# One block swept a layer at a time, saves moved ahead of signs, and late tallies moved up, in a fused four-layer graph kernel

## The chip, the cores and the metric

The kernel runs on one core of a Trainium2 chip. The metric is the device time of one execution in microseconds (us). The engines named below are TensorE (PE, matmuls; its weight loads are listed apart as PEld), VectorE (DVE), ScalarE (ACT), GpSimd (POOL) and SyncE (SP), which issues nearly all the DMAs. Each engine works through its own list of instructions in order, and the engines meet at semaphores.

## The reference

Node features `x` (4096 x 64) pass through four pre-normalised residual layers that share one 4096 x 4096 adjacency matrix `adj` (float32, 64 MB, about 0.1% of it nonzero besides the diagonal).

```python
h = relu(layernorm(x));  x = x + (1 - 0.1*h - 0.01*sum(h * (adj @ h), axis=1, keepdims=True))   # layer 0
h = relu(layernorm(x));  x = x + (adj @ h) @ weight                                              # layer 1
h = relu(layernorm(x));  x = x + adj @ (h @ W) + b                                               # layer 2
h = relu(layernorm(x));  x = x + gnn(h, adj, adj)                                                # layer 3
return x
```

Layer 3 takes the diagonal off `adj`, forms `(A > 0) @ h` and `(A < 0) @ h`, a two-valued attention whose softmax needs the number of positive and of negative entries of each row, `A @ hw`, and two GRU cells. In the text H0 is the normalised input of layer 0, H1 that of layer 1, H2 that of layer 2. In this kernel layer 1's input is made without layer 0's `sum` term, a correction that is added to `x` afterwards, so `adj @ H0` and `adj @ H1` can be formed from the same read of `adj`.

## The kernel before

**Tiling.** `adj` is cut into 8 blocks of 512 rows, and each block into 4 units of 8 chunks: a unit is 128 x 8 x 512 float32, 2 MB. There are three passes over `adj`, and so 96 uses of units, numbered n = 0 to 95 (32 to a pass). Units live in a ring of 6 slots in on-chip memory. SyncE loads them in a fixed order; the load that goes into a slot first waits until the slot's former unit is done with: used by TensorE (`used`), counted by VectorE (`tallied`), and signed by ScalarE (`signed`) (lines 274 to 280). At the end of a pass the last six units stay, and the next pass starts with them, going backwards over the blocks.

**Pass 0** takes the blocks in the order 0 to 7. For most blocks TensorE multiplies H1 and H0 side by side, a stationary operand of 128 columns (`wide_sweep`, L367, one bank of sums, 64 matmul instructions a block). For the two blocks of `PUT_OFF` (2 and 5) it sweeps H1 alone, 64 columns, even chunks into one half of the bank's partitions and odd chunks into the other (`sweep`, L355); their layer 0 is left to pass 1. **Pass 1** takes blocks 7 to 0: layer 2 with 64 columns (L406), and for the put-off blocks H0 and H2 side by side (L367). **Pass 2** is layer 3.

**Saves and tails.** When a block's sums are complete, ScalarE copies them out of the bank (`save`, L609). TensorE sweeps the first unit of the next block, and then does the small matmuls of the finished block (`tail12`, L324 or L327), which wait for the copy (`acc_saved`). VectorE follows with the residual and the next normalisation (`tail1` in pass 0, `tail2` in pass 1), in whose middle ScalarE takes a square root (`deviations`, L581).

**Tallies and signs.** Each unit is read two more times in pass 0 or 1. VectorE adds up which entries are above zero (`tally_unit`, L788 and L790, two halves a unit, plus folding at a block's end). ScalarE sums the signs (`signs`, L604, two ACTIVATEs a unit), so that the kernel can tell whether there is any negative entry. VectorE's tallies of the two blocks in `LATE` (5 and 4) are put off to pass 1 and stand there between the `tail2`s; ScalarE's signs of all blocks stand in pass 0.

**The start.** x is normalised in groups of 8 chunks: VectorE's statistics (L756 to L768), ScalarE's root (L586), VectorE's scales (L772, L774), ScalarE's 8 ACTIVATEs that write the rows (L593). `NORMS` sets the order of the eight groups (layer, unit). TensorE's first block is wide, so its first matmul needs rows of layer 1, and so two groups of rows before it.

Of the kernel before, what the change touches and what calls it, by code (L numbers as in the profile page):

```python
# [15 lines left out]
P = 128  # L16
# [24 lines left out]
WEIGHTS = (("w1i", P, D), ("iw2", P, D), ("w1s", P, D), ("w2s", P, D), ("we1", P, EV), ("we2", P, EV), ("b2", P, D), ("b_in", P, D),  # L41
# [39 lines left out]
def gnn_stack(nc, x, at, weights, biases, out):  # L81
# [15 lines left out]

    def tallies_until(n):
        return sum(m <= n for m in tally_uses)

    with ExitStack() as ctx:
# [10 lines left out]
        NOTE, REST = 0, 7  # L112
# [25 lines left out]
        w1i_sb, iw2_sb, w1s_sb, w2s_sb, we1_sb, we2_sb, b2_sb, b_in_sb, dN, whid_sb, gbias_sb, wg_sb, a2_sb, wn_sb = (  # L138
# [29 lines left out]
        x_loaded = [sem(f"x_loaded{i}") for i in range(2)]  # L168
        part_loaded = [sem(f"part_loaded{i}") for i in range(FIRST_PARTS)]
# [86 lines left out]
        @block.sync  # L256
        def _(sp):
            sp.dma_start(X[:, 0:8, :], x[:, 0:8, :]).then_inc(x_loaded[0], 16)
            n_part = UC // FIRST_PARTS
            for k in range(FIRST_PARTS):  # L260
                cs = slice(k * n_part, (k + 1) * n_part)
                sp.dma_start(ring[:, slot_of[(0, 0, 0)], cs, :], at[0, 0, :, cs, :]).then_inc(part_loaded[k], 16)
                if k == 0:
                    sp.dma_start(X[:, 8:RT, :], x[:, 8:RT, :]).then_inc(x_loaded[1], 16)
            for i, (n, slot, before) in enumerate(loads):
                p, b, u, _ = uses[n]
                if n == 0:
# [12 lines left out]
                sp.dma_start(ring[:, slot, :, :], at[b, u]).then_inc(unit_loaded[slot], 16)  # L280
# [33 lines left out]
        def _(pe):  # L314
            def tail12(p, i):


                b = blocks[p][i]
                pe.wait_ge(acc_saved, p * NB + i + 1)
                pe.wait_ge(tail_taken, p * NB + i)  # L320
                for it in range(IT):
                    cols = slice(it * P, (it + 1) * P)
                    if (b in PUT_OFF) == (p == 0):
# [35 lines left out]
            def wide_sweep(bank, k, n, first, last):  # L359

                _, _, u, slot = uses[n]
                for q in range(UC):
                    if n == 0 and q % (UC // FIRST_PARTS) == 0:
                        pe.wait_ge(part_loaded[q // (UC // FIRST_PARTS)], 16)
                    if n < UN:
                        pe.wait_ge(h1_ready, u * UC + q + 1)
                    ins = pe.matmul(PS[:, bank, :], H_buf[:, u * UC + q, (0, D)[k - 1]:(2 * D, 3 * D)[k - 1]], ring[:, slot, q, :],  # L367
                                    start=first and q == 0, stop=last and q == UC - 1)
                return ins

            def pass0():
                for n in range(PER):
                    _, b, u, _ = uses[n]
                    if n > 0:
                        wait_unit(pe, n)
                    if b >= 2 and u == 0:
# [201 lines left out]
        def _(act):  # L578
# [18 lines left out]
            def signs(n):  # L597
                wait_unit(act, n)
                if n == 0:
                    for k in range(FIRST_PARTS):  # L600
                        act.wait_ge(part_loaded[k], 16)
                for h in range(2):
                    act.drain()
                    nc.scalar.activation(pos[:, 0:4, :], ring[:, uses[n][3], h * 4:h * 4 + 4, :], ACT.Sign,  # L604
                                         accum_out=sgn_col[:, 2 * n + h:2 * n + h + 1]).then_inc(signed, 1)
# [94 lines left out]
            for first in (0, 1, 2, 4, 6, 7):  # L700
                both = range(first, first + 2 if first in (2, 4) else first + 1)
                for n in both:
                    group_deviations(n)
                for n in both:
                    group_rows(n)
            for n in range(PER):
                b, u = divmod(n, UN)
                if b > 0 and u == 0:
                    save(0, b - 1)
                signs(n)  # L710
# [12 lines left out]
        def _(dve):  # L723
# [24 lines left out]
            def group_squares(n):  # L748
# [3 lines left out]
                if layer == 0:  # L752
                    dve.wait_ge(x_loaded[0 if u == 0 else 1], 16)
# [23 lines left out]
            def tally_unit(n):  # L777
# [3 lines left out]
                if n == 0:  # L781
                    for k in range(FIRST_PARTS):
                        dve.wait_ge(part_loaded[k], 16)
# [302 lines left out]
            for first in (0, 1, 2, 4, 6, 7):  # L1086
                both = range(first, first + 2 if first in (2, 4) else first + 1)
                for n in both:
                    group_squares(n)
                for n in both:  # L1090
                    group_scales(n)
# [73 lines left out]
```

## Time and profile before

| | us |
|---|---|
| device time, median of three runs (604.26, 605.57, 752.52) | 605.57 |
| device time of the profiled execution | 605.66 |
| its span, first to last instruction | 603.5 |
| TensorE busy | 567.5 |
| VectorE busy | 394.6 |
| ScalarE busy | 221.9 |

The span is the stretch that all rows count in; the device time has 2.2 us more around it. A busy figure is a union of an engine's instructions. Matmuls overlap in the pipeline, so the mean duration of one (about 600 ns) is more than the distance from one to the next. Each float32 matmul of the program is two instructions in the rows.

### The profile page before, as it was taken

To read this page: it belongs to the slowest core of one execution; us is meant where nothing else is said; L and a number is where in the kernel's file an instruction comes from. 1 tells how busy PE (TensorE), PEld (TensorE's weight loads), DVE (VectorE), ACT (ScalarE), POOL (GpSimd) and SP (SyncE) were. 2 spreads that over 40 slices of the span, in tenths; PEclk is the share of its full clock that TensorE was granted. 3 is DMA by queue.
4 is the path that set the end of the run, shared out by engine and by line. 5 is a ranking of instruction groups with operands and counts; after the bars stand their busy time and mean duration, and the time that the engine had idled before them with its cause. 6 is when DMAs were issued, how large, how long until landed. Compare 5 with 4: busy or idle time off the path is not lost.

```text
span 603.5 us, 6483 instructions
## 1 busy us (share of the span) xinstructions
PE 567.5 (94%) x2282; PEld 250.0 (41%) x2282; DVE 394.6 (65%) x778; ACT 221.9 (37%) x348; POOL 19.8 (3%) x46
## 2 busy tenths in 40 slices
PE   0899999999999999999979999999999999999982
PEld 0344434444344443344325433445445445444530
DVE  5699999970579652466983034647676876867673
ACT  5999569494993810000000000033132221313222
POOL 0000000000000000000000000000010201011000
PEclk9999999999999999999979999999999999999987
DMA  8999897989993009999489995488898989886000
GB/s 331 427 364 409 336 385 293 380 344 376 371 430 160 1 1 370 428 429 419 160 310 429 428 430 219 167 305 343 312 340 314 346 319 343 329 296 264 1 9 9
DMA packets 13526, 179.97 MB, mean 298 GB/s; under 512 B 1584, under 2 KB 1712, under 8 KB 2864
## 3 DMA queue, kind: packets, MB, share of 16 engines
q1 hardware_dynamic: 13104, 178.45, 74.9%
q0 software_dynamic: 384, 1.05, 0.5%
q8 instruction: 20, 0.33, 0.2%
q14 instruction: 18, 0.15, 0.1%
HBM read 178.44 MB, written 1.05 MB: 297 GB/s over the span
## 4 chain that ended last, share of the span: by engine, by line
PE 75%; DVE 15%; ACT 5%; DMA 2%; issue 1%; DVEq 1%; POOL 0%; ACTq 0%; SPq 0%
PE PS L367 26%; PE PS L464 19%; PE PS L406 11%; PE PS L477 10%; DVE tally L790 8%; ACT H_buf L593 3%; PE PS L355 2%; DMA ring<-in_at 2%; PE PS L437 2%; ACT pos L604 1%; PE PS L444 1%; PE PS L324 1%; PE PS L327 1%; PE PS L452 1%; DVE tally L788 1%
## 5 line engine op out<-in xcount | busy, mean ns | idle before, releaser
L367 PE MATMUL PS<-ring,H_buf 128*128 128x512 f32 x512 | 225.7, 600 | 16.6 <-ACT H_buf L593 16.6
L367 PEld LDWEIGHTS PS<-ring,H_buf 128*128 128x128 f32 x512 | 97.4, 192 | 138.6 <-issue 136.2
L790 DVE SCALAR_TENSOR_TENSOR tally<-ring,tally 128x2048 bf16<-128x2048 f32 x56 | 128.4, 2292 | 4.5
L604 ACT ACTIVATE pos<-ring 128x2048 fp32r<-128x2048 f32 x64 | 122.3, 1911 | 5.1
L464 PE MATMUL PS<-ring,H_buf 128*64 128x512 f32 x512 | 118.6, 606 | 0.5 <-issue 0.5
L889 DVE TENSOR_SCALAR pos<-ring 128x1024 fp32r<-128x1024 f32 x128 | 81.7, 689 | 14.9 <-PE PS L477 11.3
L406 PE MATMUL PS<-ring,H_buf 128*64 128x512 f32 x384 | 87.0, 609 | 4.1 <-DMA ring<-in_at 4.1
L477 PE MATMUL PS<-pos,H3HL 128*128 128x512 f32 x256 | 67.7, 406 | 0.0
L464 PEld LDWEIGHTS PS<-ring,H_buf 128*64 128x64 f32 x512 | 34.4, 138 | 68.0 <-issue 67.9
L477 PEld LDWEIGHTS PS<-pos,H3HL 128*128 128x128 f32 x256 | 45.4, 188 | 23.1 <-issue 13.1
L609 ACT COPY saved<-PS 128x512 f32<-128x512 f32 x16 | 9.3, 580 | 115.3 <-PE PS L367 67.0
L406 PEld LDWEIGHTS PS<-ring,H_buf 128*64 128x64 f32 x384 | 27.2, 140 | 58.7 <-issue 53.0
L832 DVE TENSOR_TENSOR X<-X,PS 128x256 f32<-128x256 f32 x8 | 3.4, 422 | 66.5 <-PE PS L324 42.0
L581 ACT ACTIVATE st<-st,eps_sb 128x4 f32<-128x4 f32 x16 | 4.7, 294 | 86.7 <-DVE st L739 86.7
L296 POOL TENSOR_SCALAR_AFFINE_SELECT ring<-ring 128x128 f32<-128x128 f32 x32 | 12.9, 437 | 504.3 <-PE PS L406 363.8
L355 PE MATMUL PS<-ring,H_buf 128*64 128x512 f32 x128 | 28.3, 595 | 0.0
L650 ACT COPY saved<-PS 64x256 f32<-64x256 f32 x16 | 5.9, 368 | 60.7 <-PE PS L464 40.6
L817 DVE TENSOR_TENSOR X<-X,PS 128x256 f32<-128x256 f32 x8 | 3.3, 418 | 31.6 <-PE PS L327 28.9
L593 ACT ACTIVATE H_buf<-X,work 128x64 f32<-128x64 f32 x64 | 21.8, 427 | 2.5 <-DVE work L774 2.4
L637 ACT ACTIVATE T<-PS,pr 128x192 f32<-128x192 f32 x32 | 10.8, 421 | 21.9 <-DVE pr L926 20.0
L619 ACT COPY PS<-W 128x1800 f32<-128x1800 f32 x8 | 13.2, 1656 | 10.8 <-PE PS L422 10.8
L355 PEld LDWEIGHTS PS<-ring,H_buf 128*64 128x64 f32 x128 | 8.8, 137 | 17.7 <-issue 17.5
(121 smaller groups left out, 327.3 us busy)
## 6 DMA issues: line engine op xcount, KB each, us to landing
ring<-in_at SPq DMA_DIRECT2D x83, 2048.0 KB, 9.5
ring<-in_at SPq DMA_DIRECT2D x4, 512.0 KB, 7.5
out<-X POOLq DMA_DIRECT2D x8, 128.0 KB, 4.9
W<-in_weights SPq DMA_DIRECT2D x1, 980.0 KB, 14.4
X<-in_x SPq DMA_DIRECT2D x1, 768.0 KB, 6.0
X<-in_x SPq DMA_DIRECT2D x1, 256.0 KB, 3.6
T<-in_biases SPq DMA_DIRECT2D x1, 225.0 KB, 15.0
```

What stands on the lines that cost most here:

```text
L296: ins = nc.gpsimd.affine_select(out=A, in_=A, compare_op=ALU.not_equal, fill=0.0, base=0, pattern=[[-1, P]], channel_multiplier=1)
L355: ins = pe.matmul(PS[half, bank, :], rows[:, u * UC + q, :], ring[:, slot, q, :], start=first and q < 2, stop=last and q >= UC - 2)
L367: ins = pe.matmul(PS[:, bank, :], H_buf[:, u * UC + q, (0, D)[k - 1]:(2 * D, 3 * D)[k - 1]], ring[:, slot, q, :], start=first and q == 0, ...
L406: ins = pe.matmul(PS[half, 4 + i % 2, :], H2[:, c, :], ring[:, slot, q, :], start=j == 0 and q < 2, stop=j == UN - 1 and q >= UC - 2)
L437: pe.matmul(G4[:, it, 0:HID], hT[half, it // 2, :], whid_sb[half, :], start=False, stop=False, skip_group_check=True)
L464: ins = pe.matmul(PS[half, ACC_A, :], H3[:, u * UC + q, :], ring[:, slot, q, :], start=j == 0 and q < 2, stop=j == UN - 1 and q >= UC - 2)
L477: ins = pe.matmul(PS[:, ACC_P, :], H3HL[:, u * UC + q, :], pos[:, (k * UC + q) % POS, :], start=j == 0 and q == 0, stop=j == UN - 1 and q ...
L593: nc.scalar.activation((H0, H1)[layer][:, u * UC + q, :], X[:, u * UC + q, :], ACT.Relu, bias=group_st[:, n, q, 6:7], scale=group_st[:, n, ...
L604: nc.scalar.activation(pos[:, 0:4, :], ring[:, uses[n][3], h * 4:h * 4 + 4, :], ACT.Sign, accum_out=sgn_col[:, 2 * n + h:2 * n + h + 1]).t ...
L619: nc.scalar.copy(G[:, :, 0:GATES], gbias_sb.rearrange("p (o g) -> p o g", o=1).to_broadcast([P, n, GATES]))\
L790: ins = dve.scalar_tensor_tensor(tally4[:], A, 0.0, tally4[:], ALU.is_gt, ALU.add)
L889: dve.tensor_scalar(pos[:, at_:at_ + 2, :], ring[:, slot, q:q + 2, :], 0.0, None, ALU.is_gt).then_inc(masked, 1)
```

## The change

1. **Block 0, a layer at a time.** `first_block` replaces the wide sweep of block 0: eight sweeps of 64 columns in the order of `SWEEPS` (= `NORMS`), layer 0 into bank 0 and layer 1 into bank 1, even and odd chunks into the two halves of the partitions. Each matmul waits for its own chunk of rows of its own layer. The tail of block 0 adds the two halves with a doubled identity (`i2`, one more weight of 64 columns), and the save copies two banks at once. `NOTE`, a bank of small results, moves from 0 to 3.
2. **Norms one at a time.** `NORMS` is now units 0 and 1 of layer 0, the same of layer 1, then units 2 and 3 of layer 0 and of layer 1, and each group's statistics, root, scales and rows stand together, where two pairs of groups were interleaved before.
3. **Loads.** x is loaded in three pieces (8, 8, 16 chunks) instead of two; units 0 and 1 both come in four parts; the weights and biases stand behind units 0 to 3, where they stood behind 0 and 1.
4. **Saves ahead of signs in pass 0.** The save of block 0 stands before the signs of unit 2 (n = 2); the saves of the put-off blocks 2 and 5 stand before the signs of their own fourth unit's place (n = 11 and n = 23) and no longer behind them.
5. **Late signs and late tallies.** ScalarE's signs of blocks 4 and 5 move from pass 0 to pass 1, behind the `deviations` of the tails; VectorE's eight late tallies stand 2, 4, 2 behind `tail2(0)`, `tail2(1)`, `tail2(2)`, where they stood 1, 3, 3, 1 behind `tail2(0)` to `tail2(3)`. A load no longer waits for signs that are not its slot's.

```diff
-NORMS = ((0, 0), (0, 1), (1, 0), (0, 2), (1, 1), (0, 3), (1, 2), (1, 3))
-FIRST_PARTS = 4
+NORMS = ((0, 0), (0, 1), (1, 0), (1, 1), (0, 2), (0, 3), (1, 2), (1, 3))
+PARTS = 4
+PART = UC // PARTS
+X_LOADS = ((0, 8), (8, 16), (16, 32))
+SWEEPS = NORMS
...
+    def late_after(i):
+
+        late = tally_uses[PER - UN * len(LATE):]
+        return late[(0, 2, 6)[i]:(2, 6, 8)[i]] if i < 3 else []
...
-                if i == 2:
+                if i == UN:
                     sp.dma_start(W[:], weights).then_inc(w_loaded, 16)
                     sp.dma_start(bias_more, biases).then_inc(w_loaded, 16)
...
-                        sp.wait_ge(signed, 2 * min(before + 1, PER))
+                        sp.wait_ge(signed, 2 * tallies_until(before))
...
+                    if p == 0 and b == 0:
+                        pe.matmul(first_tail(p)[:, it, :], saved[:, 0, cols], i2_sb, start=True, stop=True)
+                        ins = pe.matmul(second_tail(p)[:, it, :], saved[:, 1, cols], w1s_sb, start=True, stop=True)
+                    elif (b in PUT_OFF) == (p == 0):
...
+            def first_block():
+
+                for layer, u in SWEEPS:
+                    slot = uses[u][3]
+                    if u >= 2:
+                        wait_unit(pe, u)
+                    for q in range(UC):
+                        c = u * UC + q
+                        if u < 2 and q % PART == 0:
+                            pe.wait_ge(part_loaded[u][q // PART], 16)
+                        pe.wait_ge((h0_ready, h1_ready)[layer], c + 1)
+                        half = slice(D * (q % 2), D * (q % 2) + D)
+                        ins = pe.matmul(PS[half, layer, :], (H0, H1)[layer][:, c, :], ring[:, slot, q, :],
+                                        start=u == 0 and q < 2, stop=u == UN - 1 and q >= UC - 2)
+                    if layer == 1:
+                        ins.then_inc(used, 1)
...
             def save(p, i):
                 act.wait_ge(used, p * PER + (i + 1) * UN)
-                nc.scalar.copy(saved[:, 0, :], PS[:, 4 + i % 2, :]).then_inc(acc_saved, 1)
+                if p == 0 and i == 0:
+                    nc.scalar.copy(saved[:, 0:2, :], PS[:, 0:2, :]).then_inc(acc_saved, 1)
+                else:
+                    nc.scalar.copy(saved[:, 0, :], PS[:, 4 + i % 2, :]).then_inc(acc_saved, 1)
...
             for n in range(PER):
                 b, u = divmod(n, UN)
-                if b > 0 and u == 0:
+                if n == 2:
+                    save(0, 0)
+                if b > 1 and u == 0 and b - 1 not in PUT_OFF:
                     save(0, b - 1)
-                signs(n)
+                if b in PUT_OFF and u == UN - 1:
+                    save(0, b)
+                if b not in LATE:
+                    signs(n)
                 if b > 0 and u == 1:
                     deviations(norms_before(0, b - 1), IT)
...
                 save(1, i)
                 deviations(norms_before(1, i), IT)
+                for n in late_after(i):
+                    signs(n)
...
-            late = tally_uses[PER - UN * len(LATE):]
             for i in range(NB - 1):
                 tail2(i)
-                for n in late[max(0, 3 * i - 2):max(0, 3 * i + 1)]:
+                for n in late_after(i):
                     tally_unit(n)
```

How instructions move on two engines, at the three places that matter. On ScalarE in pass 0, from the last rows of layer 1 (L593 before, L624 now) to the save of block 3; `pos,sgn_col<-ring` are signs (two to a unit), `saved<-PS` is a save, `st<-st,eps_sb` a root of `deviations`. Before:

```order
L593 ACTIVATE H_buf<-X,work 128x64 x8
L604 ACTIVATE pos,sgn_col<-ring 128x2048 x8
L609 COPY saved<-PS 128x512
L604 ACTIVATE pos,sgn_col<-ring 128x2048 x4
L581 ACTIVATE st<-st,eps_sb 128x4
L604 ACTIVATE pos,sgn_col<-ring 128x2048 x4
L609 COPY saved<-PS 128x512
L604 ACTIVATE pos,sgn_col<-ring 128x2048 x4
L581 ACTIVATE st<-st,eps_sb 128x4
L604 ACTIVATE pos,sgn_col<-ring 128x2048 x4
L609 COPY saved<-PS 128x512
...
```

and now:

```order
L624 ACTIVATE H_buf<-X,work 128x64 x8
L636 ACTIVATE pos,sgn_col<-ring 128x2048 x4
L642 COPY saved<-PS 128x1024
L636 ACTIVATE pos,sgn_col<-ring 128x2048 x8
L612 ACTIVATE st<-st,eps_sb 128x4
L636 ACTIVATE pos,sgn_col<-ring 128x2048 x4
L644 COPY saved<-PS 128x512
L636 ACTIVATE pos,sgn_col<-ring 128x2048 x4
L612 ACTIVATE st<-st,eps_sb 128x4
L636 ACTIVATE pos,sgn_col<-ring 128x2048 x2
L644 COPY saved<-PS 128x512
L636 ACTIVATE pos,sgn_col<-ring 128x2048 x6
```

The save of block 0 stands two units of signs earlier, that of block 2 one unit earlier (behind two signs instead of four, after the second root). The save of block 1 keeps its place. The save of block 3 stands, before and now, behind the third root and four signs.

On TensorE the program's start: before, 32 wide matmuls of block 0 and 8 of block 1 in one row; now 64 narrow ones of block 0 and then the 8 wide ones. Before:

```order
L367 MATMUL PS<-ring,H_buf 128x512 x40
L342 MATMUL PS<-W 128x2
L343 MATMUL PS<-W 128x192
L327 MATMUL PS<-W,saved 128x64 x8
L367 MATMUL PS<-ring,H_buf 128x512 x24
```

and now:

```order
L397 MATMUL PS<-ring,H_buf 64x512 x64
L381 MATMUL PS<-ring,H_buf 128x512 x8
L360 MATMUL PS<-W 128x2
L361 MATMUL PS<-W 128x192
L339 MATMUL PS<-W,saved 128x64
```

Behind block 0 the order on TensorE is the same as it was, to the end of the program.

On VectorE in pass 1, the late tallies (`tally<-ring` is one half of a unit, `tally<-tally` is a fold) between the first instructions of the tails (`X<-X,PS`). Before, from `tail2(1)` on, the rows inside a tail left out:

```order
L832 TENSOR_TENSOR X<-X,PS 128x256
...
L790 SCALAR_TENSOR_TENSOR tally<-ring,tally 128x2048 x6
L794 TENSOR_TENSOR tally<-tally 128x1024
...
L832 TENSOR_TENSOR X<-X,PS 128x256
...
L788 TENSOR_SCALAR tally<-ring 128x2048
L790 SCALAR_TENSOR_TENSOR tally<-ring,tally 128x2048 x5
L832 TENSOR_TENSOR X<-X,PS 128x256
```

and now:

```order
L871 TENSOR_TENSOR X<-X,PS 128x256
...
L829 SCALAR_TENSOR_TENSOR tally<-ring,tally 128x2048 x4
L833 TENSOR_TENSOR tally<-tally 128x1024
...
L827 TENSOR_SCALAR tally<-ring 128x2048
L829 SCALAR_TENSOR_TENSOR tally<-ring,tally 128x2048 x3
L871 TENSOR_TENSOR X<-X,PS 128x256
```

The first two units of block 4 (one L788 or L827 and three L790 or L829) stood behind `tail2(2)` and stand now ahead of it.

## Rows read from the trace of the kernel before

**Rows 1.** The page: part 2, granted clock in 40 slices; part 6, a DMA's landing.

```profile
PEclk9999999999999999999979999999999999999987
...
T<-in_biases SPq DMA_DIRECT2D x1, 225.0 KB, 15.0
```

**Rows 2.** The waits of TensorE, 20 to 380 us: total, times, longest.

```profile
PE PS L406 <- DMA ring<-in_at: 4.1, 1, 4.1
PE PS L324 <- ACT saved L609: 0.5, 1, 0.5
```

**Rows 3.** The chain that ended last, in order of time: start, duration, what.

```profile
31.94 1.23 DVE tally L788
...
90.34 1.91 ACT pos L604
...
98.59 0.48 ACT saved L609
99.12 1.10 PE PS L324 x8
...
300.02 11.09 DMA ring<-in_at
```

**Rows 4.** The timeline of the start, ScalarE's rows of H: start, duration, idle before.

```profile
7.31 2.75 ACT L593 ACTIVATE H_buf<-X,work 128x64 f32<-128x64 f32 x8 [0.52 <-DVE work L774]
...
16.05 5.41 ACT L593 ACTIVATE H_buf<-X,work 128x64 f32<-128x64 f32 x16
...
31.84 2.76 ACT L593 ACTIVATE H_buf<-X,work 128x64 f32<-128x64 f32 x8 [0.52 <-DVE work L774]
```

**Rows 5.** The timeline of TensorE, 0 to 400 us.

```profile
16.64 37.51 PE L367 MATMUL PS<-ring,H_buf 128*128 128x512 f32 x80 [16.64 <-ACT H_buf L593]
...
80.04 1.11 PE L327 MATMUL PS<-W,saved 64*128 64x64 f32 x16
81.07 10.52 PE L355 MATMUL PS<-ring,H_buf 128*64 128x512 f32 x48
91.53 7.13 PE L367 MATMUL PS<-ring,H_buf 128*128 128x512 f32 x16
...
100.06 27.69 PE L367 MATMUL PS<-ring,H_buf 128*128 128x512 f32 x64
127.68 1.11 PE L327 MATMUL PS<-W,saved 64*128 64x64 f32 x16
...
299.94 7.09 PE L406 MATMUL PS<-ring,H_buf 128*64 128x512 f32 x32
311.15 6.09 PE L406 MATMUL PS<-ring,H_buf 128*64 128x512 f32 x16 [4.13 <-DMA ring<-in_at]
```

**Rows 6.** The timeline of ScalarE, 30 to 400 us.

```profile
76.56 0.58 ACT L609 COPY saved<-PS 128x512 f32<-128x512 f32 x1 [4.70 <-PE PS L367]
...
124.19 0.56 ACT L609 COPY saved<-PS 128x512 f32<-128x512 f32 x1
...
280.50 0.58 ACT L609 COPY saved<-PS 128x512 f32<-128x512 f32 x1 [17.58 <-PE PS L367]
```

**Rows 7.** The timeline of VectorE, 45 to 320 us.

```profile
259.92 0.42 DVE L832 TENSOR_TENSOR X<-X,PS 128x256 f32<-128x256 f32 x1 [10.08 <-PE PS L324]
...
264.59 14.16 DVE L790 SCALAR_TENSOR_TENSOR tally<-ring,tally 128x2048 bf16<-128x2048 f32 x6
...
280.12 0.69 DVE L798 TENSOR_REDUCE pos_col<-tally 128x1 f32<-128x512 bf16 x1
...
285.20 0.42 DVE L832 TENSOR_TENSOR X<-X,PS 128x256 f32<-128x256 f32 x1 [4.39 <-PE PS L327]
...
291.61 1.23 DVE L788 TENSOR_SCALAR tally<-ring 128x2048 bf16<-128x2048 f32 x1
```

**Rows 8.** Stretches: us, PE busy (instructions), granted clock, DMA share, GB/s.

```profile
311.15:317.24 6.09, 6.09 (x17) 0.59 0.63 210
581.87:590.65 8.78, 8.78 (x34) 0.81 0.01 3
```

More of the change, by code:

```diff
@@ L108, in gnn_stack @@
         PS = ctx.enter_context(nc.psum_tensor("PS", [P, 8, 512], F32))
-        NOTE, REST = 0, 7
+        NOTE, REST = 3, 7
         ACC_A, ACC_P, ACC_M, ACC_N = 2, 3, 4, 5
@@ L166, in gnn_stack @@
         bias_more = T1[:].rearrange("p t g -> p (t g)")[:, 0:GATES]
-        x_loaded = [sem(f"x_loaded{i}") for i in range(2)]
-        part_loaded = [sem(f"part_loaded{i}") for i in range(FIRST_PARTS)]
+        x_loaded = [sem(f"x_loaded{i}") for i in range(len(X_LOADS))]
+        part_loaded = [[sem(f"part_loaded{u}_{i}") for i in range(PARTS)] for u in range(2)]
         unit_loaded = [sem(f"unit_loaded{i}") for i in range(NSLOT)]
@@ L257, in _, with load_x @@
         def _(sp):
[L258 to L264, printed above, removed]
+            def load_x(i):
+                lo, hi = X_LOADS[i]
+                sp.dma_start(X[:, lo:hi, :], x[:, lo:hi, :]).then_inc(x_loaded[i], 16)
+            load_x(0)
+            load_x(1)
+            for u in range(2):
+                for k in range(PARTS):
+                    cs = slice(k * PART, (k + 1) * PART)
+                    sp.dma_start(ring[:, slot_of[(0, 0, u)], cs, :], at[0, u, :, cs, :]).then_inc(part_loaded[u][k], 16)
+                if u == 0:
+                    load_x(2)
             for i, (n, slot, before) in enumerate(loads):
                 p, b, u, _ = uses[n]
-                if n == 0:
+                if n < 2:
                     sp.sem_inc(unit_loaded[slot], 16)
                     continue
-                if i == 2:
+                if i == UN:
                     sp.dma_start(W[:], weights).then_inc(w_loaded, 16)
@@ L369, in wide_sweep @@
                 return ins
+            def first_block():
[13 more added lines that the diff above has]
+                        ins.then_inc(used, 1)
             def pass0():
-                for n in range(PER):
+                first_block()
+                for n in range(UN, PER):
                     _, b, u, _ = uses[n]
-                    if n > 0:
-                        wait_unit(pe, n)
-                    if b >= 2 and u == 0:
+                    wait_unit(pe, n)
+                    if b >= 3 and u == 0:
                         pe.wait_ge(acc_saved, b - 1)
@@ L384, in pass0 @@
                         weight_products()
-                    if b > 0 and u == 0:
+                    if u == 0:
                         tail12(0, b - 1)
@@ L597, in signs @@
             def signs(n):
+                at_ = 2 * tally_uses.index(n)
                 wait_unit(act, n)
-                if n == 0:
-                    for k in range(FIRST_PARTS):
-                        act.wait_ge(part_loaded[k], 16)
+                if n < 2:
+                    for k in range(PARTS):
+                        act.wait_ge(part_loaded[n][k], 16)
                 for h in range(2):
@@ L699, in _ @@
             act.drain()
[L700 to L705, printed above, removed]
+            for n in range(len(NORMS)):
+                group_deviations(n)
+                group_rows(n)
             for n in range(PER):
                 b, u = divmod(n, UN)
-                if b > 0 and u == 0:
+                if n == 2:
+                    save(0, 0)
+                if b > 1 and u == 0 and b - 1 not in PUT_OFF:
                     save(0, b - 1)
-                signs(n)
+                if b in PUT_OFF and u == UN - 1:
+                    save(0, b)
+                if b not in LATE:
+                    signs(n)
                 if b > 0 and u == 1:
@@ L752, in group_squares @@
                 if layer == 0:
-                    dve.wait_ge(x_loaded[0 if u == 0 else 1], 16)
+                    dve.wait_ge(x_loaded[min(u, 2)], 16)
                 else:
@@ L780, in tally_unit @@
                 wait_unit(dve, n)
-                if n == 0:
-                    for k in range(FIRST_PARTS):
-                        dve.wait_ge(part_loaded[k], 16)
+                if n < 2:
+                    for k in range(PARTS):
+                        dve.wait_ge(part_loaded[n][k], 16)
                 for h in range(2):
@@ L1085, in _ @@
             dve.memset(V[:], NEG_INF).then_inc(consts_made, 1)
[L1086 to L1091, printed above, removed]
+            for n in range(len(NORMS)):
+                group_squares(n)
+                group_scales(n)
             for n in range(PER):
@@ L1135 @@
         "w1i": np.concatenate([a["L1_gnn_weight"], np.eye(D, dtype=f32)]),
-        "iw2": np.concatenate([np.eye(D, dtype=f32), a["L2_gnn_W"]]), "w1s": twice(a["L1_gnn_weight"]),
+        "iw2": np.concatenate([np.eye(D, dtype=f32), a["L2_gnn_W"]]), "i2": twice(np.eye(D, dtype=f32)), "w1s": twice(a["L1_gnn_weight"]),
         "w2s": twice(a["L2_gnn_W"]), "we1": twice(wih_e[:, :D].T), "we2": twice(wih_e[:, D:].T),
```

11 lines of the change are left out of this document (3 added, 8 removed).

## The prediction

> **What bounds the kernel now.** I read the waits of TensorE first, then the chain, then the timelines around each place where TensorE stands still.
>
> TensorE starts at 16.64 us [rows 5] and hardly stops before the end of pass 1: between 20 and 380 us its two longest waits are 4.1 us for a load and 0.5 us for a save of ScalarE [rows 2]. So up to there the time is TensorE's work, plus its late start, plus these waits. The start: its first matmul follows 0.59 us behind the rows of layer 1 that ScalarE begins at 16.05 [rows 4]. The first matmuls run slowly: 80 instructions of L367 take 37.5 us from 16.64, where 64 take 27.7 us later on (80 would take 34.6) [rows 5], so the start costs some 3 us more.
>
> The chain shows what the waits hide. From 31.94, when VectorE begins to tally, it runs through VectorE and ScalarE, not TensorE, to 99.12, where TensorE's tail of block 2 waits for the save that ScalarE began at 98.59, behind two units of signs from 90.34 on [rows 3]. In this stretch, then, TensorE is not the pace-setter: it only had as much work as VectorE and ScalarE let it have by 99. Further on the same pair holds the save of block 3, which begins at 124.19 right behind signs, with no idle time before it [rows 6].
>
> The third place is in pass 1: TensorE is free after 307.03 (299.94 + 7.09) and starts block 3's last unit at 311.15 [rows 5], on a load issued at 300.02 and 11.09 us under way [rows 3]. That load waited for its slot, which VectorE's late tallies of block 4 gave back at 300.0. Behind the wait the granted clock is 0.59 of full in 311.15 to 317.24 [rows 8], most of it at the lower of its two levels (1.2 and 2.4 GHz); slice 21 of the page dips to 7 tenths [rows 1], and 16 instructions take 6.09 us where 32 took 7.09 [rows 5].
>
> **The change, part by part.**
>
> *Norms, x in three pieces.* Each group costs a round of VectorE statistics, root, scales and ScalarE's rows. ScalarE wrote its last group from 31.84 to 34.6 [rows 4]. Eight rounds of some 3.5 us from 7.31 give 7.31 + 7 x 3.5 = 31.8: the same. So VectorE's tallies still begin at about 31.9 and ScalarE's signs at 34.7, and everything behind them that does not wait for TensorE keeps its time.
>
> *Block 0 in narrow sweeps.* TensorE may start 0.59 behind 7.31, at 7.9. A narrow block of one layer is 64 instructions; 48 took 10.46 us (81.07 to 91.53) [rows 5], so the 128 of both layers take 27.9, with the slow start of 3.1 us 31.0: TensorE ends block 0 at 38.9. Each sweep takes 3.5 us and each round of rows 3.5, and TensorE starts behind with the slow clock, so it does not catch up with the rows: the last (34.6) are there before its last sweep. Before, block 0 ended at 16.64 + 37.51 - 6.9 (block 1's first unit) = 47.2. Lead: **8.3 us**. The doubled identity in the tail costs some 0.6 (16 instructions with 128 rows, at twice the 1.11 of 16 with 64 at most). The load order costs nothing: the weights are used behind block 1's first unit, at 38.9 + 6.9 = 45.8. They were issued in the first 6 us and took 15.0 to land [rows 1]; two more units ahead of them, at the 11.09 us of the slowest row [rows 3], make 43 at the latest.
>
> *What becomes of the lead.* VectorE's part of the chain is untouched, and it does not wait for TensorE there. The save of block 1 keeps its place; ScalarE was free for it at 71.86 (76.56 less 4.70 idle) [rows 6], so it can be taken at 72.4; TensorE reaches that tail at 80.04 - 8.3 + 0.6 = 72.3: no wait worth naming. The save of block 2 moves ahead of one unit of signs. Two units take 98.59 - 90.34 = 8.25, so it starts 4.1 earlier, at 94.5, and TensorE passes at 95.0 instead of 99.12. TensorE gets there (one unit behind 91.53, at 98.6 before) at 90.9. **So 4.1 us of the lead turn into a wait of 4.1 us**, where 0.5 stood. From 99.12 to the tail of block 3 at 127.68 TensorE had 28.6 us of work [rows 3, 5]: it would now be there at 123.6, and meets the save of block 3, which starts at 124.19 as before and lets it pass at 124.7. So pass 0 can gain 3.0 us at most. The 4.1 us of standing still is as long as the wait behind which the clock fell, and that fall cost 6.09 - 3.5 = 2.5 us [rows 5, 8]; behind the wait of 0.5 the page shows no dip [rows 1]. If it costs 2.5, TensorE reaches 126.1 and the gain is 1.6; if nothing, 3.0. I take 1.8 as the loss, nearer to the first, since it depends on where in the wait the clock falls: 125.4, gain **2.3**. The Trainium skill, TensorE: Matmul & The Clock Gate, "Why this matters for your kernels", warns of idle gaps between bursts of matmuls, behind which the clock is back at half rate. The row behind the 4.1 us wait agrees; by that rule alone the loss would be the full 2.5 and the sum below 597.4 instead of 596.7. From there to pass 1 TensorE has its work in front and the late blocks leave VectorE and ScalarE free (ScalarE even sheds eight units of signs), so the gain is carried on.
>
> *Late tallies.* In the old times: `tail2(1)` begins at 259.92 and tallies follow at 264.59; six halves took 14.16 us, so 2.36 each, and a fold then ran until 280.81, 2.1 us [rows 7]. Now eight halves follow, one of them the cheap first half of a block (1.23 instead of 2.36 [rows 3]), and the fold: 18.9 - 1.1 + 2.1 = 19.9. Block 4's first two units are tallied at 284.5, not 300.0, just before `tail2(2)` can start at 285.20 [rows 7]. ScalarE's signs, newly there, must also be done: four units at 4.1 are 16.5 and fit in the 17.58 us in which it stood idle before 280.50, with 1.1 to spare [rows 6]. Then the slot waits for TensorE itself, which releases `tail2(2)` at 285.20 and needs 3.5 us more for block 4's second unit: 288.7. A load from there that takes the same 11.09 us lands at 299.8; TensorE wants it at 307.03. The wait of 4.1 and the slow 16 instructions go: 317.24 - 299.94 - 3 x 3.5 = **6.7 us**. What comes next, block 2's first unit, waits for the tally behind `tail2(2)` (291.61 [rows 7] + 4.7 = 296.3), lands by 307.4 and is wanted at 310.5: this is the next thing to be late, with 3 us in hand.
>
> *Sum:* 605.66 - 2.3 - 6.7 = **596.7 us** (the profiled execution; the median is 0.09 lower). At the end of the program another stretch of half clock (581.87 to 590.65, granted 0.81, 8.78 us for 32 instructions that take 7.0) [rows 8] can fall otherwise when all is shifted: 1.8 either way. So this case holds 605.66 - 3.0 - 6.7 - 1.8 = 594.2 to 605.66 - 1.6 - 6.7 + 1.8 = 599.2.
>
> **The rivals.**
>
> *The lead lasts.* If the saves did not stop TensorE, 605.66 - 8.3 + 0.6 - 6.7 = 591.3. For it: two saves move forward. Against it: the chain from 31.94 to 98.59 has no TensorE in it [rows 3], and block 3's save does not move. 6%.
>
> *The pass-1 wait stays.* If the signs in pass 1 end late, or a load does, the slot comes back no sooner: 605.66 - 2.3 = 603.4; half of it, 600. For it: four units of signs have about 1 us to spare before a save. Against: TensorE needs that save a unit later. 9%.
>
> *A cold first block (the other side).* Narrow sweeps that wait for each group of rows could work in bursts, and the slow start, 3.1 us now, would then last through block 0. Each sweep costs 3.5 us more at half speed, seven of them 24.5. TensorE would reach the tail of block 2 at 115.4, not 90.9, so 16.3 later than the 99.1 of before, and the time is 605.66 + 16.3 - 6.7 = 615.3. It decides from the fifth slow sweep on: equal to before means an arrival at 99.1 + 6.7 = 105.8, 14.9 behind 90.9, and four sweeps are 14. Against it: at half speed TensorE is slower than the rows, so it is never idle and has no reason to stay slow. The Trainium skill, TensorE: Matmul & The Clock Gate, "Loop structure matters more than you think", warns of a loop that waits before each batch of matmuls, which then run at the low clock; by that rule this rival would be the outcome. 4%.
>
> The forecast has 78%; the other 3% are gains that I don't see, to 593 and below.
>
> **Numbers.** 596.7, with a range of 593.0 to 600.5: the forecast's own, the half-way case of the second rival, and below it a little for the unseen gains. About 2% (12 us) is what a measurement of this kernel is asked to tell from no change; 593.5 is that line. Faster by more: the first rival and the unseen gains, 9%; slower by more 2%; within 89%.
>
> **What would show it.** TensorE's first matmul at about 7.9 and block 0 done near 39. A TensorE wait on ScalarE's save near 91, some 4 us, followed by a granted clock below full; a smaller one, or none, near 124. VectorE's first tally still at 31.9. No wait of TensorE for a load in pass 1, and pass 2 entered some 9 us earlier than before. I am wrong if VectorE's tallies start sooner or run shorter, if the clock behind the wait costs much more than 2.5, or if a save in pass 1 is late.

## The result and the profile after

The changed kernel takes 595.5 us (median of four runs, 594.23 to 597.1), the kernel before 605.43: a ratio of 0.985, 95% interval 0.982 to 0.987. One of the four runs before, 752.52 us, was a slow one; the ratio is of fast runs alone. The gain is clear of the noise and, at some 1.5%, smaller than the 2% that the prediction names. The forecast was 596.7, inside a range of 593.0 to 600.5. The profiled execution took 595.70 us with a span of 593.6, 9.9 us less than the span before.

Lines are those of the changed kernel from here on: L397 is block 0's narrow sweep, L381 the wide sweep (L367 before), L373 the narrow one of a put-off block (L355), L437 the narrow sweep of pass 1 (L406), L339, L342 and L345 tails (L339 that of block 0; L324 and L327 before), L642 and L644 the saves, L636 the signs, L827 and L829 the tallies. Tails come one unit late: the tail of block 2 stands behind block 3's first unit, and its L342 waits for the save of block 2.

First the waits of TensorE from 0 to 380 us (total, times, longest), which answer to [rows 2]; the start of the program is in them this time:

```profile
PE PS L397 <- ACT H_buf L624: 7.6, 1, 7.6
PE PS L342 <- ACT saved L644: 2.3, 1, 2.3
PE PS L397 <- DMA ring<-in_at: 1.4, 4, 0.7
PE PS L345 <- ACT saved L644: 1.2, 1, 1.2
PE PS L495 <- issue: 0.3, 1, 0.3
```

The start is 7.6 us instead of 16.6. The wait of 4.1 us for a load in pass 1 is gone. In their place stand two waits for saves of ScalarE, 2.3 and 1.2 us (0.5 before), and four short ones for parts of unit 1.

The timeline of TensorE puts places to them (start, duration, idle before), beside [rows 5]:

```profile
7.61 5.94 PE L397 MATMUL PS<-ring,H_buf 128*64 128x512 f32 x16 [7.61 <-ACT H_buf L624]
13.89 1.08 PE L397 MATMUL PS<-ring,H_buf 128*64 128x512 f32 x4 [0.35 <-DMA ring<-in_at]
...
18.19 21.68 PE L397 MATMUL PS<-ring,H_buf 128*64 128x512 f32 x100 [0.67 <-DMA ring<-in_at]
39.80 7.13 PE L381 MATMUL PS<-ring,H_buf 128*128 128x512 f32 x16
...
85.27 7.13 PE L381 MATMUL PS<-ring,H_buf 128*128 128x512 f32 x16
94.74 1.10 PE L342 MATMUL PS<-W,saved 128*128 128x64 f32 x8 [2.34 <-ACT saved L644]
95.68 27.68 PE L381 MATMUL PS<-ring,H_buf 128*128 128x512 f32 x64
124.58 1.11 PE L345 MATMUL PS<-W,saved 64*128 64x64 f32 x16 [1.22 <-ACT saved L644]
...
296.85 10.52 PE L437 MATMUL PS<-ring,H_buf 128*64 128x512 f32 x48
307.30 7.13 PE L381 MATMUL PS<-ring,H_buf 128*128 128x512 f32 x16
```

Read it against [rows 5] for where the time came from. Block 0 ends at 39.80, 7.4 us ahead of the 47.2 before. At the tail of block 3, 124.58 against 127.68, 3.1 us are left. They are carried without change to 296.85 against 299.94. Then block 3's last three units take 10.5 us in one piece, where 7.09 + 4.1 of waiting + 6.09 stood, and block 2 begins at 307.30 against 317.17: 9.9 us. Pass 2 and the end only shift.

The chain that ended last, between 84 and 130 us (start, duration, what), says who sets the pace there, beside [rows 3]:

```profile
95.29 2.29 DVE tally L829
...
115.43 0.30 ACT st L612
115.81 1.91 ACT pos L636
...
124.06 0.48 ACT saved L644
124.58 1.11 PE PS L345 x16
```

VectorE's tallies, ScalarE's root, two units of signs, the save: the same line as before, now met by TensorE at the tail of block 3 instead of that of block 2.

In pass 1 the timeline of VectorE has the late tallies where the change put them, beside [rows 7]:

```profile
256.82 0.42 DVE L871 TENSOR_TENSOR X<-X,PS 128x256 f32<-128x256 f32 x1 [5.33 <-PE PS L342]
...
274.34 7.04 DVE L829 SCALAR_TENSOR_TENSOR tally<-ring,tally 128x2048 bf16<-128x2048 f32 x3
282.11 0.42 DVE L871 TENSOR_TENSOR X<-X,PS 128x256 f32<-128x256 f32 x1 [0.73 <-PE PS L345]
```

Block 4's first two units are tallied at 281.4 (274.34 + 7.04), ahead of `tail2(2)`, which still waits 0.73 us for TensorE. The second unit's slot, which had waited for the tally until 300.0, now waits for TensorE, which is done with that unit at about 285.5. Its load is issued at 285.6, 14.4 us earlier than before, and lands 10.7 us later, at 296.3; TensorE wants it at about 303.8.

### The profile page after: what moved, and what is told of

It is laid out like the page before. It is cut to its first block, busy times and chain, and to the rows that moved or that the text cites. A ratio compares the mean times of both kernels' runs of the same rounds, so it can differ in the third digit from the quotient of the medians.

```text
span 593.6 us, 6632 instructions
## 1 busy us (share of the span) xinstructions
PE 566.3 (95%) x2346; PEld 247.7 (42%) x2346; DVE 394.3 (66%) x778; ACT 222.6 (38%) x348; POOL 18.7 (3%) x46
## 4 chain that ended last, share of the span: by engine, by line
PE 74%; DVE 16%; ACT 6%; DVEq 2%; issue 1%; DMA 1%; POOL 0%; ACTq 0%
PE PS L381 22%; PE PS L495 19%; PE PS L437 14%; PE PS L508 10%; DVE tally L829 9%; ACT H_buf L624 3%; PE PS L373 2%; PE PS L468 2%; ACT pos L636 1%; PE PS L475 1%; PE PS L342 1%; PE PS L345 1%; PE PS L483 1%; DVE tally L827 1%; DVE pos L928 1%
## 5 line engine op out<-in xcount | busy, mean ns | idle before, releaser
L381 PE MATMUL PS<-ring,H_buf 128*128 128x512 f32 x448 | 195.3, 594 | 0.0
L829 DVE SCALAR_TENSOR_TENSOR tally<-ring,tally 128x2048 bf16<-128x2048 f32 x56 | 128.4, 2292 | 4.5
L381 PEld LDWEIGHTS PS<-ring,H_buf 128*128 128x128 f32 x448 | 84.2, 190 | 105.6 <-issue 105.5
L636 ACT ACTIVATE pos<-ring 128x2048 fp32r<-128x2048 f32 x64 | 122.3, 1911 | 6.0 <-DMA ring<-in_at 1.0
L495 PE MATMUL PS<-ring,H_buf 128*64 128x512 f32 x512 | 118.6, 605 | 0.3 <-issue 0.3
L928 DVE TENSOR_SCALAR pos<-ring 128x1024 fp32r<-128x1024 f32 x128 | 81.5, 688 | 14.4 <-PE PS L508 10.4
L437 PE MATMUL PS<-ring,H_buf 128*64 128x512 f32 x384 | 84.4, 594 | 0.0
L495 PEld LDWEIGHTS PS<-ring,H_buf 128*64 128x64 f32 x512 | 34.3, 138 | 67.8 <-issue 67.8
L437 PEld LDWEIGHTS PS<-ring,H_buf 128*64 128x64 f32 x384 | 26.7, 137 | 52.4 <-issue 52.0
L644 ACT COPY saved<-PS 128x512 f32<-128x512 f32 x15 | 8.7, 579 | 89.3 <-PE PS L381 53.4
L397 PE MATMUL PS<-ring,H_buf 128*64 128x512 f32 x128 | 30.9, 632 | 9.0 <-ACT H_buf L624 7.6
L373 PE MATMUL PS<-ring,H_buf 128*64 128x512 f32 x128 | 28.3, 595 | 0.0
L624 ACT ACTIVATE H_buf<-X,work 128x64 f32<-128x64 f32 x64 | 22.1, 427 | 4.2 <-DVE work L813 4.2
L397 PEld LDWEIGHTS PS<-ring,H_buf 128*64 128x64 f32 x128 | 10.7, 145 | 28.3 <-issue 21.7
```

The costliest lines, as they stand in the source:

```text
L373: ins = pe.matmul(PS[half, bank, :], rows[:, u * UC + q, :], ring[:, slot, q, :], start=first and q < 2, stop=last and q >= UC - 2)
L397: ins = pe.matmul(PS[half, layer, :], (H0, H1)[layer][:, c, :], ring[:, slot, q, :], start=u == 0 and q < 2, stop=u == UN - 1 and q >= UC - 2)
L437: ins = pe.matmul(PS[half, 4 + i % 2, :], H2[:, c, :], ring[:, slot, q, :], start=j == 0 and q < 2, stop=j == UN - 1 and q >= UC - 2)
L495: ins = pe.matmul(PS[half, ACC_A, :], H3[:, u * UC + q, :], ring[:, slot, q, :], start=j == 0 and q < 2, stop=j == UN - 1 and q >= UC - 2)
L624: nc.scalar.activation((H0, H1)[layer][:, u * UC + q, :], X[:, u * UC + q, :], ACT.Relu, bias=group_st[:, n, q, 6:7], scale=group_st[:, n, ...
L829: ins = dve.scalar_tensor_tensor(tally4[:], A, 0.0, tally4[:], ALU.is_gt, ALU.add)
```

## The experiments

**Theory:** the two halves of the change are separate. In pass 1 the late tallies alone held a slot and so a load. In pass 0 the early start is worth only as much as ScalarE's saves let through, and those hang on VectorE's tallies, which start no earlier. **Rivals:** the early start is worth itself; the late signs had to move too; the saves do not bind.

**1. The late tallies alone,** on the kernel before:

```diff
-                for n in late[max(0, 3 * i - 2):max(0, 3 * i + 1)]:
+                for n in late[(0, 2, 6)[i]:(2, 6, 8)[i]] if i < 3 else []:
```

> The kernel before with one line of the change alone: the late tallies stand 2, 4, 2 behind the first three tails of pass 1, the signs stay in pass 0, block 0 stays wide. Theory (the wait in pass 1 was the slot that a late tally held): TensorE waits for no load in pass 1, the granted clock does not fall there, and the whole 6.7 us of pass 1 come from this line: 605.4 - 6.7 = 598.7 us. Rival (the late signs had to move too, or the load is late for another reason): the wait stays or only gets shorter, 602 to 605 us.

Measured: 598.45 us (598.14 to 598.79), ratio 0.989 (0.987 to 0.991), before at 605.1 in the same rounds. Between 20 and 380 us TensorE has one wait left, 1.5 us for the save of block 2, and none for a load. The 6.7 us are this line's.

**2. The start alone:** the changed kernel with saves, signs and late tallies as before.

```diff
-                if n == 2:
-                    save(0, 0)
-                if b > 1 and u == 0 and b - 1 not in PUT_OFF:
+                if b > 0 and u == 0:
                     save(0, b - 1)
-                if b in PUT_OFF and u == UN - 1:
-                    save(0, b)
...
-                for n in late_after(i):
+                for n in late[max(0, 3 * i - 2):max(0, 3 * i + 1)]:
```

> The change without its last two parts: block 0 swept a layer at a time, norms and loads as changed, but every save where it stood before and signs and late tallies as before. Theory (ScalarE's saves and not TensorE set the pace up to 124 us): TensorE ends block 0 near 39.8 as in the changed kernel, then waits some 4 us for the save of block 0 at about 51 and again for the save of block 2 until about 98.9; it enters pass 1 when the kernel before does, and the time is that of before within 0.5 us, about 605.1. Rival (the early start is worth itself): 605.4 - 7.4 = 598.0 us.

Measured: 604.62 us, ratio 1.000 (0.998 to 1.002). The lead of 7.4 us is worth nothing by itself. Its timeline shows where it goes first:

```profile
39.86 7.13 PE L381 MATMUL PS<-ring,H_buf 128*128 128x512 f32 x16
...
52.09 0.69 PE L339 MATMUL PS<-W,saved 128*128 128x64 f32 x2 [4.36 <-ACT saved L642]
...
55.56 22.45 PE L381 MATMUL PS<-ring,H_buf 128*128 128x512 f32 x48
```

and its stretch behind that wait (us, PE busy, granted clock, DMA share, GB/s) what the wait costs on top:

```profile
52.09:58.90 6.81, 6.81 (x20) 0.50 1.00 427
```

TensorE meets the save of block 0 4.36 us early, and then runs 6.8 us at the lower clock. The expected second wait, at the tail of block 2, did not come: with the time lost to the clock TensorE was there at 99.99, when that save (98.38 to 98.95) was done. So the time is as expected by another road. The waits for loads in pass 1 came to 3.7 us.

**3. The saves of blocks 2 and 5 back behind the place of the signs of units 11 and 23,** on the changed kernel (unit 23 has no signs in pass 0 any more, so for block 5 this moves nothing):

```diff
-                if b > 1 and u == 0 and b - 1 not in PUT_OFF:
+                if b > 1 and u == 0:
                     save(0, b - 1)
-                if b in PUT_OFF and u == UN - 1:
-                    save(0, b)
```

> The changed kernel with the saves of blocks 2 and 5 back behind the signs of their fourth unit's place; nothing else. Theory: the save of block 2 starts at 98.3 instead of 94.1, TensorE passes there at 98.9 instead of 94.7 after a wait of 6.5 us, and the end moves by 2.9 to 3.1 us (TensorE now meets the save of block 3 without waiting): 598.5 us. If a wait this long lets the granted clock fall as the 4.1 us wait did in the kernel before, 2.5 us more: 601. Rival (this save is not what binds): 595.5 us.

Measured: 599.77 us (599.19 to 601.51), 4.3 above the changed kernel. TensorE waited 5.3 us (it came later than I had put it), the clock fell behind the wait (granted 0.56 from 98.5 to 105.3), and the tail of block 3 was reached at 130.0 instead of 124.6. The save binds.

**4. The saves of blocks 2 and 3 ahead of all signs behind the same root:**

```diff
-                if n == 2:
-                    save(0, 0)
-                if b > 1 and u == 0 and b - 1 not in PUT_OFF:
+                if n in (2, 8, 10, 14):
+                    save(0, (2, 8, 10, 14).index(n))
+                if b > 4 and u == 0 and b - 1 not in PUT_OFF:
                     save(0, b - 1)
-                if b in PUT_OFF and u == UN - 1:
+                if b == 5 and u == UN - 1:
                     save(0, b)
```

> The changed kernel with the saves of blocks 2 and 3 ahead of all signs that wait for the same root (the save of block 2 before the signs of unit 10, that of block 3 before those of unit 14). Theory (what is left of the lead is lost at these two saves alone, 2.3 and 1.2 us): TensorE waits at neither, passes the tail of block 3 at about 121.0 instead of 124.6, and the time is 595.5 - 3.6 = 591.9 us. Rival (VectorE's tails or the loads are right behind the saves and take their place): 594 to 595.5 us, with a TensorE wait on a load or a root.

Measured: 592.51 us (591.55 to 592.99), ratio to before 0.979 (0.976 to 0.981). Both waits for saves are gone, and the tail of block 3 is reached at 121.64, 2.9 us earlier than in the changed kernel; in this execution block 0 ended at 40.75, 0.95 later, hence not the full 3.6. What is left of the lead was lost at these two saves.

**5. The predicted wait of 4.1 us, made:** the save of block 2 between the two ACTIVATEs of the signs of unit 11.

```diff
                 for h in range(2):
+                    if n == 11 and h == 1:
+                        save(0, 2)
                     act.drain()
```

> The changed kernel with the save of block 2 put between the two ACTIVATEs of the signs of unit 11, 2.1 us later than in the changed kernel: the wait of some 4 us at the tail of block 2 that the prediction had put there. Theory of the prediction (a wait of 4.1 us lets the granted clock fall, at a cost of about 2.5 us): the save starts at 96.2, TensorE waits 3.5 to 4.4 us, the clock falls behind it, the tail of block 3 is reached at about 128 instead of 124.6, and the time is 595.5 + 3.4 = 599. Rival (the clock holds through a wait of this length here): the tail is reached at 125.4, 596.3 us.

Measured: 597.59 us (596.28 to 598.28). Its timeline and two stretches (columns as above):

```profile
96.39 1.97 PE L342 MATMUL PS<-W,saved 128*128 128x64 f32 x8 [4.10 <-ACT saved L646]
98.14 29.80 PE L381 MATMUL PS<-ring,H_buf 128*128 128x512 f32 x64
127.88 1.11 PE L345 MATMUL PS<-W,saved 64*128 64x64 f32 x16
```

```profile
92.29:96.39 4.10, 0.01 (x1) 0.90 0.56 240
96.39:102.40 6.01, 6.01 (x13) 0.50 0.70 248
```

The wait is 4.10 us, the clock falls behind it, and from the save to the tail of block 3 it takes 31.5 us instead of 28.6: the fall costs 2.9 us, and the tail is reached at the expected 128. The median moved by 2.1 us only, not 3.4. Between the two profiled executions (597.30 and 595.70) it is 1.6: 3.3 at the tail of block 3, less 1.65 near the end of the program, where the same 32 instructions took 7.09 us here and 8.74 in the changed kernel's profile.

**6. The late tallies back,** on the changed kernel (the slices of experiment 1 reversed, signs left in pass 1).

```diff
-                for n in late_after(i):
+                for n in late[max(0, 3 * i - 2):max(0, 3 * i + 1)]:
                     tally_unit(n)
```

> The changed kernel with the late tallies back at 1, 3, 3, 1 behind the tails; the late signs stay in pass 1. Theory (the tallies alone took the wait of pass 1 away): the wait for a load comes back before the last unit of block 3, with the fall of the clock behind it, and the time is 595.5 + 6.7 = 602.2 us. Rival (the shorter waits of the loads for signs, or other loads' times, have a part in it): 597 to 600 us.

Measured: 601.75 us (600.99 to 602.35), 6.25 above the changed kernel. The timeline of TensorE has waits for loads back, in three places. The first two:

```profile
305.82 3.65 PE L437 MATMUL PS<-ring,H_buf 128*64 128x512 f32 x16 [1.44 <-DMA ring<-in_at]
311.92 7.13 PE L381 MATMUL PS<-ring,H_buf 128*128 128x512 f32 x16 [2.45 <-DMA ring<-in_at]
```

The third, 1.21 us, stands before the last unit of pass 1, and TensorE entered pass 2 behind another 1.2 us. On this profile's chain a late tally of block 4 ends at 302.08, the load that waited for it is on its way from 302.13 for 9.74 us, and block 2's first unit begins at 311.92. No fall of the clock lies behind these shorter waits (granted 1.00 in the sweeps behind the first two). The sum is what theory said, its pieces are not: the fall of the clock with one long wait is not part of the mechanism, the late slot is.

**7. The signs of blocks 4 and 5 back in pass 0,** late tallies as changed:

```diff
-                        sp.wait_ge(signed, 2 * tallies_until(before))
+                        sp.wait_ge(signed, 2 * min(before + 1, PER))
...
-                if b not in LATE:
-                    signs(n)
+                signs(n)
...
-                for n in late_after(i):
-                    signs(n)
```

> The changed kernel with the signs of blocks 4 and 5 back in pass 0 and each load waiting for signs as before; late tallies as changed. Theory (ScalarE is free behind 124 us and in pass 1 alike, so this move is worth nothing): 595.5 us within 1. Rival (those signs held the saves of blocks 4 and 5 or the loads of the late units back): 597 us or more, with a TensorE wait on a save between 140 and 165 us.

Measured: 594.75 us (594.43 to 595.72), and TensorE waits for no save between 140 and 165 us. That move is worth nothing.

**8 and 11. The last piece of x behind unit 1,** on experiment 4's kernel:

```diff
-                if u == 0:
+                if u == 1:
                     load_x(2)
```

> The kernel with the saves of blocks 2 and 3 ahead of the signs, and the last piece of x (16 chunks, 0.5 MB) loaded behind unit 1's four parts instead of ahead of them. Theory (the second sweep of block 0 waits for unit 1's parts, four waits of 1.4 us in all, and VectorE's rounds have room since no save binds any more): the parts land 1.2 us earlier, block 0 ends about 1.2 us earlier, 592.5 - 1.2 = 591.3 us. Rival (the norms wait for x and pass the delay on to all that follows): 592.5 us or more.

Measured: 590.04 us (589.89 to 591.79), ratio to before 0.975 (0.973 to 0.977), 2.5 us under experiment 4, where 1.2 were expected. The waits of block 0 for loads fall from 1.5 us there to 0.2, and block 0 ends at 38.5. At the tail of block 3 the profile is 1.3 us ahead of experiment 4's (120.33 against 121.64); another 1.7 lie in the 32 instructions near the end (7.09 against 8.78), which this move does not touch. Once more, in the same rounds as the changed kernel:

> The kernel with the saves of blocks 2 and 3 ahead of the signs and the last piece of x behind unit 1, again: theory 590.0 to 591.3 us, 4 to 5.5 us under the changed kernel in the same rounds; rival (the first figure was a lucky one): 592.5 us.

Measured: 589.79 us (589.46 to 592.69), ratio to before 0.974 (0.972 to 0.976), 5.85 us under the changed kernel. The profile fell on the slowest of these runs, 592.69. In it block 0 waits 1.0 us for loads and ends at 39.77, and VectorE waits 1.78 us for the last piece of x, so that ScalarE's fifth group of rows begins at 22.35 instead of 21.14 in experiment 8: the rival of experiment 8 came true in this execution. The 32 instructions near the end took 8.59. So the size of this step varies from execution to execution, and the runs do not show how much of the gain in the medians is the move's and how much the end's. In both profiles a new name stands at the tail of block 2, here of the first:

```profile
PE PS L397 <- ACT H_buf L624: 7.7, 1, 7.7
PE PS L342 <- DVE work L845: 0.7, 1, 0.7
```

L845 is VectorE's layer 0 term of block 1's tail: TensorE now waits for VectorE itself, 0.7 us (0.6 in the second profile). This is the fastest version here, and this is the longest single wait left in pass 0 behind the start.

**9. The saves of blocks 2 and 5 ahead, without the new start,** on experiment 1's kernel:

```diff
-                if b > 0 and u == 0:
+                if b > 0 and u == 0 and b - 1 not in PUT_OFF:
                     save(0, b - 1)
+                if b in PUT_OFF and u == UN - 1:
+                    save(0, b)
                 signs(n)
```

> The kernel with the late tallies alone moved up (block 0 wide, signs in pass 0), and the saves of blocks 2 and 5 ahead of the signs of their fourth unit's place. Theory (start and saves are worth something only together: alone the early start meets the old save, and the early save meets the old start): this save move is worth the wait that stood there, 0.5 to 1.5 us, 597 to 598.4 us. Rival (the save move itself brings what the changed kernel gains over the moved tallies): 595.5 us.

Measured: 596.98 us (596.46 to 599.48), 1.5 under experiment 1, whose wait there was 1.46 us. The tail of block 3 is reached at 126.12, where it was 127.68 before and is 124.58 in the changed kernel. So of the 9.9 us between the profiles before and after, 6.8 lie in pass 1, which are the late tallies (experiment 1: 6.7), 1.6 are this save, and 1.5 are what the early start adds once the save lets it through. In times of the same rounds that last step is 596.98 against 595.64 of experiment 10, 1.3 us, less than the spread of either.

**10. The changed kernel again:**

> The changed kernel itself, on the same chip and in the same rounds as the next: 595.5 us. If the clock's fall behind the wait at block 2's tail depends on where the wait happens to lie, its runs spread over some 2 us, and another profile may show the fall that the first did not.

Measured: 595.64 us (593.9 to 596.32), ratio 0.984 (0.982 to 0.986). Its profile shows the fall of the clock that the first did not (stretches, columns as above; the wait for the save was 2.04 us):

```profile
95.12:98.63 3.51, 3.51 (x7) 0.51 0.35 75
98.63:105.00 6.37, 6.37 (x16) 1.00 0.95 363
```

It cost 0.4 us: TensorE reached the tail of block 3 at 124.43, 1.02 us behind the start of that block's save (123.41), where in the first profile it waited for this save and began 0.61 behind its start. Without the fall it would have stood there for some 1.2 us.

## Why the prediction held, step by step

The frame held: a lead at the start that ScalarE's saves eat down to 3 us, and a wait in pass 1 that goes with the late tallies. Sizes and one step were off. That the sum came within 1.2 us of the median is in part luck: a fall of the clock in pass 0 and another near the end of the program come and go between executions, each worth up to 1.8 us.

- **Norms and tallies in their old place: as predicted.** ScalarE's last group of rows begins at 31.61 (31.8 forecast, 31.84 before); all of the chain is some 0.25 us earlier, as the first piece of x landed that much sooner (3.28 us on its way, 3.57 before).
- **The lead: 7.4 instead of 8.3.** The term of 27.9 + 3.1 us for block 0 left out that unit 1 is still landing when the second sweep wants it. "The load order costs nothing" was wrong: I had looked at the weights in the new load order and not at unit 1's own parts, with 0.5 MB of x ahead of the first of them. There are four waits, 1.4 us of idle time and 2.1 counted from start to start. Experiment 8 took the idle time down to 0.2, experiment 11 to 1.0. The other way, TensorE began 0.3 earlier, and the slow start took 2.3 instead of 3.1 (16 instructions in 5.94 us, 3.65 later on).
- **The doubled identity: 1.0 us instead of 0.6.** From the end of block 1's first unit to its second, 46.87 to 49.44 against 54.07 to 55.65.
- **The wait at the tail of block 2: 2.3 instead of 4.1 us.** TensorE came at 92.4 instead of 90.9, 1.3 of it by the two terms above, and was let through at 94.74 instead of 95.0. Their errors cost nothing in the end, since they only shortened this wait.
- **The step that failed: the fall of the clock behind that wait, put at 1.8 us.** In the profile there is none (stretches, columns as above):

```profile
92.40:94.74 2.34, 0.00 (x0) 1.00 0.95 406
94.74:99.70 4.96, 4.96 (x18) 1.00 0.38 99
```

For the wait that I had forecast, a fall was right and the 2.5 us of its full price near (experiment 5: 4.10 us, fall, 2.9 us), but the wait was shorter. With 2.0 to 3.0 us it goes either way, in four profiles with the same order of instructions up to here: behind 2.34 us no fall; behind 2.04 (experiment 10) and 2.96 (experiment 6) a fall that costs 0.4 us at the tail of block 3, as the next save hides the rest; behind 2.73 (experiment 7) one that costs 1.8, the tail reached at 126.37. So the term is 0 to 1.8 us from execution to execution, and the sum took its upper end. The rule of the Trainium skill (TensorE: Matmul & The Clock Gate, "Why this matters for your kernels"), that idle gaps between bursts of matmuls bring the half rate back, holds at 4.10, 4.36 and 5.3 us of idle time. The sum that follows from it, 597.4, is too high here, because the gap was not that long.
- **The gain of pass 0: 3.1 us instead of 2.3,** the most that I had allowed (3.0). TensorE meets the save of block 3 with 1.2 us to wait, as said for the case without a fall (there 124.7 - 123.6 = 1.1).
- **Pass 1: 6.8 us (317.17 - 307.30 less the 3.1 carried in), 6.7 predicted.** (The prediction's own terms, 317.24 - 299.94 - 10.5, give 6.8.) Block 4's first two units are tallied at 281.4; the forecast's 284.5 less the 3.1 carried in is the same, and so is the issue of the load at 285.6 (288.7 less 3.1). The first unit of block 2, named as the next to be late, was not.
- **The end of the program, 1.8 either way: not in this profile** (8.74 us against 8.78), by chance: in experiments 2, 3, 5, 6, 7, 8 and 10 the same 32 instructions took 7.09. The two profiles of the changed kernel, the first and experiment 10's:

```profile
571.86 8.74 PE L495 MATMUL PS<-ring,H_buf 128*64 128x512 f32 x32
571.71 7.09 PE L495 MATMUL PS<-ring,H_buf 128*64 128x512 f32 x32
```

The executions took 595.70 and 593.90 us, so 1.65 of the 1.8 us between them lie here.

*The rivals.* The lead does not last by itself (experiment 2). The pass-1 wait did not stay, and the signs in pass 1 cost nothing (7): the four units that stand together there end at 276.50, 0.9 us before the next save can start. The cold first block did not come: from 12 us on the first block runs at full speed, and its last 100 instructions take 21.7 us. The Trainium skill, TensorE: Matmul & The Clock Gate, "Loop structure matters more than you think", warns of a long wait for a DMA between matmuls; the four waits in block 0 were short, 0.19 to 0.67 us, and no slow stretch lies behind them.

## What to carry to other kernels

An early start is worth what the next engine in line lets through: follow the chain from the place where the start stops mattering, and move the copies that release the bottleneck ahead of bulk work that nobody waits for. Here two edits that are worth nothing and 1.5 us alone were worth 3 together, and one more move of two copies another 3. Work that holds a buffer should be placed by when the buffer's next load must start, not by when its own result is wanted.

## What the runs showed of the hardware that was not expected

Half clock for TensorE followed idle times of 2.04, 2.58, 2.73 and 2.96 us in some executions (granted 0.51 for 3.5 us in experiment 10, 0.50 for 6.2 us in experiment 7), and did not follow 2.34 us in the changed kernel and 2.45 us in experiment 6. Behind the waits of 4.10, 4.13, 4.36 and 5.3 us it always came. Near the end of the program the same wait of 2.38 or 2.39 us stands in all 13 profiles; behind it the clock fell in six of them (before, after, experiments 1, 4, 9 and 11) and held in seven, a difference of 1.5 to 1.7 us. In pass 0 a fall cost 0.4 to 1.8 us where TensorE would have waited for the next save anyway (experiments 6, 7 and 10), and 2.9 to 3.3 us where it would not (experiments 2, 3 and 5).
